# Float32 input projections, normalisation on GpSimd, and other PSUM banks for the output projections in a decoder layer

### What is the reference?

```python
x = x + self_attention(layernorm(x))          # causal, rotary, decay bias; Wqkv, Wo
x = x + cross_attention(layernorm(x), ctx)    # q from x, k and v from ctx; biases; W_o
x = x + down(silu(gate(layernorm(x))) * up(layernorm(x)))   # int weights / 127, hidden 384
```

### Which lines change?

Normalisation moves from VectorE to GpSimd (means and inverse deviations get two buffers), and the self, cross and context inputs are no longer split: they are turned and projected in float32, with the unsplit weights and without the factor 16. Only the FFN's input keeps its two float16 parts. The self output projection writes the cross projection's bank (5), the cross output projection the FFN's up bank (7), with the waits that this needs. Setup work on VectorE falls away or moves.

```diff
+        A.projection, B.projection = B.lin[:, 0:D], F.up[:, 0:D]
...
 # GpSimd
+            def normalize(n, lag, p):
+                t = later(p, lag)
+                pool.wait_ge(rstd_ready, index(t, 1))
+                pool.tensor_scalar(normed[n][:], x_of(p), moments[:, t.u, n, 0:1], rstd[:, t.u, n:n + 1], ALU.subtract, ALU.mult).then_inc(normed_ready[n], 1)
...
             def step(at):
-                split_context(at(3))
                 add_rotation(at(1))
                 inverse_deviation(at(0))
+                normalize_cross(at(3))
+                normalize_self(at(0))
                 split_low(at(1))
-                split_cross(at(3))
-                split_self(at(0))
                 hidden_low(at(7))
+                normalize_ffn(at(6))
                 cross_low(at(3))
                 split_ffn(at(6))
                 add_out_bias(at(4))
...
 # VectorE
-                dve.tensor_tensor(x_of(p), s.scores[:, 1, 0:D], x_of(p), ALU.add).then_inc(s.x_updated, 1)
+                dve.tensor_tensor(x_of(p), s.projection, x_of(p), ALU.add).then_inc(s.x_updated, 1)
...
                 maximum(A, at(2))
-                normalize(1, LAG_CROSS, at(3))
                 split_max(A, at(2))
                 ffn_gated(at(7))
-                normalize(0, 0, at(0))
                 invert(B, at(5))
                 scale_mixed(B, at(5))
                 ffn_hidden(at(7))
                 add_residual(B, at(5))
-                normalize(2, LAG_FFN, at(6))
                 add_qk_bias(at(3))
...
 # TensorE
-                turn_parts(A.lin, 0, split[0]).then_inc(A.inputs_turned, 1)
+                pe.transpose(A.lin[:, 0:TOK], normed[0][:], ident[:]).then_inc(A.inputs_turned, 1)
...
-                mm(A.lin[:, 0:3 * D], A.inputsT[:, 0, 0], w_self16[:, 0], True)
-                mm(A.lin[:, 0:3 * D], A.inputsT[:, 0, 0], w_self16[:, 1], False)
-                mm(A.lin[:, 0:3 * D], A.inputsT[:, 0, 1], w_self16[:, 0], False).then_inc(A.qkv_ready, 1)
+                mm(A.lin[:, 0:3 * D], A.inputsT[:, 0], w_self, True).then_inc(A.qkv_ready, 1)
...
-                for part_in, part_w in ((0, 0), (0, 1), (1, 0)):
-                    mm(B.lin[:, 0:D], B.inputsT[:, 0, part_in], w_cross16[:, part_w, 0:D], part_in + part_w == 0)
-                    last = mm(B.lin[:, D:3 * D], B.inputsT[:, 1, part_in], w_cross16[:, part_w, D:3 * D], False)
-                last.then_inc(B.qkv_ready, 1)
+                mm(B.lin[:, 0:D], B.inputsT[:, 0], w_cross[:, 0:D], True)
+                mm(B.lin[:, D:3 * D], B.inputsT[:, 1], w_cross[:, D:3 * D], False).then_inc(B.qkv_ready, 1)
...
             def scores(s, p):
                 pe.wait_ge(s.slots_turned[p.u], half_count(p, 16))
                 if p.first >= 1:
-                    pe.wait_ge(s.x_updated, index(p))
+                    pe.wait_ge(s.mixedT_ready, index(p))
...
-            def project(s, w, p):
-                pe.wait_ge(s.mixedT_ready, index(p, 1))
-                mm(s.scores[:, 1, 0:D], s.mixedT[:], w, True).then_inc(s.projected, 1)
+            def project_self(p):
+                pe.wait_ge(A.mixedT_ready, index(p, 1))
+                if p.first >= 1:
+                    pe.wait_ge(cross_qk_ready, index(p))
+                    pe.wait_ge(B.values_ready, index(p))
+                mm(A.projection, A.mixedT[:], w_self_out, True).then_inc(A.projected, 1)
+
+            def project_cross(p):
+                pe.wait_ge(B.mixedT_ready, index(p, 1))
+                if p.first >= 2:
+                    pe.wait_ge(F.hidden_ready, index(p, -1))
+                mm(B.projection, B.mixedT[:], w_cross_out, True).then_inc(B.projected, 1)
...
             def gate_up(p):
                 pe.wait_ge(F.inputT_ready, index(p, 1))
+                pe.wait_ge(B.x_updated, index(p, 1))
+                if p.first + 1 < PAIRS:
+                    pe.wait_ge(B.x_updated, index(p, 2))
```

More of the change, by code:

```diff
@@ L27 @@
 DEQUANT = 1.0 / 127.0
-W_SCALE = 16.0
 MASKED = -1e30
@@ L69, in constants @@
         "c_float": packed(F32, k[:, None] * freq[None, :], k[:, None], ones.reshape(128, 2 * 4 * DH)),
-        "c_half": np.eye(128, dtype=np.float16),
+        "c_eye": np.eye(128, dtype=np.float32),
         "c_bfloat": packed(BF16, np.eye(128), np.tile(future, (2, 8)), np.tile(np.eye(SEQ), (2, 8)), pick.reshape(128, 8 * SEQ)),
@@ L92, in build @@
         ones = c_float[:, DH // 2 + 1:].rearrange("p (i m) -> p i m", i=2)
+        ident = sb("ident", [128, 128])
         ident16 = sb("ident16", [128, 128], F16)
@@ L141, in build @@
         late_setup_done = sem("late_setup_done")
+        ident16_ready = sem("ident16_ready")
         dve_setup = sem("dve_setup")
@@ L150, in build @@
         stats = sb("stats", [128, 3, 6])
-        moments = sb("moments", [128, 3, 2])
+        moments = sb("moments", [128, 2, 3, 2])
         var_eps = sb("var_eps", [128, 3])
-        rstd = sb("rstd", [128, 3])
+        rstd = sb("rstd", [128, 2, 3])
         moments_ready = sem("moments_ready")
@@ L156, in build @@
         rstd_ready = sem("rstd_ready")
-        split_high = [sem(f"{n}_input_high") for n in ("self", "cross", "ffn", "context")]
-        split_done = [sem(f"{n}_input_split") for n in ("self", "cross", "ffn", "context")]
+        split_high = sem("ffn_input_high")
+        split_done = sem("ffn_input_split")
         normed_ready = [sem(f"{n}_normed_ready") for n in ("self", "cross", "ffn")]
         normed = [sb(f"{n}_normed", [128, D]) for n in ("self", "cross", "ffn")]
-        split = [sb(f"{n}_split", [128, 2, D], F16) for n in ("self", "cross", "ffn", "context")]
+        split = sb("ffn_split", [128, 2, D], F16)
         def attention_state(n, bank, score_bank):
@@ L165, in attention_state @@
             s.causal = n == "self"
-            s.cleared = self_cleared if s.causal else cross_cleared
             s.lin, s.scores = psum[:, bank, :], psum[:, score_bank:score_bank + 2, :]
-            s.inputsT = sb(f"{n}_inputsT", [128, 2, 2, TOK], F16)
+            s.inputsT = sb(f"{n}_inputsT", [128, 2, TOK])
             s.slots = sb(f"{n}_slots", [128, 2, 2, HEADS, SLOT], F16)
@@ L275, in _ @@
             sp.dma_start(w_both[:, 0:4 * D], a["w_both"][:, 0:4 * D]).then_inc(self_loaded, 16)
-            sp.dma_start(ident16[:], a["c_half"]).then_inc(self_loaded, 16)
+            sp.dma_start(ident[:], a["c_eye"]).then_inc(self_loaded, 16)
             sp.dma_start(x_chunk(X_FIRST, X_SECOND), x_d[:, X_FIRST:X_SECOND, :]).then_inc(x_second_loaded, 16)
@@ L282, in load_context @@
                 if p.first >= 2:
-                    sp.wait_ge(split_done[3], index(p, -1))
+                    sp.wait_ge(B.inputs_turned, index(p, -1))
                 sp.dma_start(context[:, p.u, :], a["ctx"][p.first * TOK:(p.first + 1) * TOK, :]).then_inc(context_loaded[p.u], 16)
@@ L323, in _, with turn_ident @@
             pool.memset(A.values[:], 0.0).then_inc(self_cleared, 1)
+            pool.memset(B.slots[:], 0.0)
+            pool.memset(B.values[:], 0.0).then_inc(cross_cleared, 1)
             pool.wait_ge(self_cleared, 1)
[L326 to L330, removed]
+            pool.wait_ge(cross_cleared, 1)
+            def turn_ident():
+                pool.wait_ge(self_loaded, 48)
+                pool.tensor_copy(ident16[:], ident[:]).then_inc(ident16_ready, 1)
             def inverse_deviation(t):
                 pool.wait_ge(moments_ready, index(t, 1))
-                pool.tensor_tensor(var_eps[:], moments[:, :, 1], eps[:].broadcast_to([128, 3]), ALU.add).then_inc(var_ready, 1)
+                pool.tensor_tensor(var_eps[:], moments[:, t.u, :, 1], eps[:].broadcast_to([128, 3]), ALU.add).then_inc(var_ready, 1)
                 pool.wait_ge(var_ready, index(t, 1))
-                pool.tensor_tensor(rstd[:], var_eps[:], minus_half[:].broadcast_to([128, 3]), ALU.pow).then_inc(rstd_ready, 1)
+                pool.tensor_tensor(rstd[:, t.u], var_eps[:], minus_half[:].broadcast_to([128, 3]), ALU.pow).then_inc(rstd_ready, 1)
             @for_live_pairs
@@ L354, in split_low, with normalize_self, normalize_cross, normalize_ffn @@
                 pool.tensor_tensor(A.slots[:, p.u, 1, :, 8:16], rot[:, 1], A.slots[:, p.u, 1, :, 0:8], ALU.subtract).then_inc(A.low_ready, 1)
-            def split_input(n, source, turned, p):
+            def normalize(n, lag, p):
+                t = later(p, lag)
+                pool.wait_ge(rstd_ready, index(t, 1))
+                pool.tensor_scalar(normed[n][:], x_of(p), moments[:, t.u, n, 0:1], rstd[:, t.u, n:n + 1], ALU.subtract, ALU.mult).then_inc(normed_ready[n], 1)
+            @for_live_pairs
+            def normalize_self(p):
                 if p.first >= 1:
[L360 to L363, removed]
+                    pool.wait_ge(A.inputs_turned, index(p))
+                normalize(0, 0, p)
             @for_live_pairs
-            def split_self(p):
-                pool.wait_ge(normed_ready[0], index(p, 1))
```

(143 more changed lines are left out.)

22 lines of the change are left out of this document (removed).

### Where does the old version spend its time?

The page is one execution under the profiler, slowest core; times in us unless marked ns, Lnnn a source line. Parts: engine busy times, 40 slices in busy tenths (PEclk is TensorE's granted clock), DMA queues, the critical chain, the costliest instruction groups (busy, mean ns, idle before and its releaser), DMA issues.

```text
span 773.2 us, 50041 instructions
## 1 busy us (share of the span) xinstructions
PE 651.5 (84%) x21698; PEld 489.7 (63%) x21698; DVE 648.3 (84%) x1721; ACT 498.2 (64%) x1478; POOL 515.6 (67%) x1113
## 2 busy tenths in 40 slices
PE   0567899889898989889889889989998989988873
PEld 0345666666676667666667666667666666666652
DVE  3448899998999989998899889988998999988753
ACT  1346767676776767676767667767676767676531
POOL 4356676776767776777677767776776677676533
PEclk9969999999999999999999999999999999999955
DMA  5553332433333333433343333443433342424110
GB/s 169 130 95 61 59 65 59 72 60 68 56 72 65 67 58 65 72 59 59 65 68 64 62 62 63 68 60 64 72 60 58 66 73 58 62 62 73 42 23 11
DMA packets 163404, 51.20 MB, mean 66 GB/s; under 512 B 137968, under 2 KB 162672, under 8 KB 163184
## 3 DMA queue, kind: packets, MB, share of 16 engines
q1 hardware_dynamic: 162320, 46.49, 34.0%
q10 hardware_dynamic: 864, 1.50, 0.6%
HBM read 10.22 MB, written 4.19 MB: 19 GB/s over the span
## 4 chain that ended last, share of the span: by engine, by line
PE 40%; POOL 18%; DVE 17%; issue 13%; ACT 9%; DVEq 2%; ACTq 1%; POOLq 0%
PE psum L755 33%; PE psum L762 7%; POOL rstd L337 5%; ACT cross_values L466 4%; POOL cross_split L363 3%; POOL self_slots L353 2%; POOL cross_split L361 2%; DVEq L634 2%; POOL self_slots L354 2%; DVE moments L636 2%; ACT self_inputsT L436 2%; DVE self_inv_sum L691 2%; DVE x_all L703 2%; DVE cross_qk L672 2%; ACT cross_slots L454 1%
## 5 line engine op out<-in xcount | busy, mean ns | idle before, releaser
L400 POOL TENSOR_TENSOR ffn_hidden<-ffn_hidden 128x384 f16<-128x384 f32 x64 | 58.7, 918 | 119.4 <-ACT ffn_hidden L518 119.4
L755 PE MATMUL psum<-self_stacked 32*64 32x64 f16 x4096 | 88.2, 195 | 4.6 <-issue 2.6
L755 PE MATMUL psum<-cross_stacked 32*64 32x64 f16 x4096 | 86.7, 195 | 3.3 <-issue 2.8
L501 ACT ACTIVATE cross_probs<-psum 128x1024 f32<-128x1024 f32 x64 | 65.5, 1023 | 37.1 <-PE psum L755 37.1
L755 PEld LDWEIGHTS psum<-cross_stacked 32*64 32x64 f16 x4096 | 66.4, 108 | 34.7 <-issue 34.3
L679 DVE TENSOR_REDUCE cross_neg_max<-psum 128x16 f32<-128x1024 f32 x64 | 78.4, 1225 | 5.7 <-PE psum L755 4.4
L679 DVE TENSOR_REDUCE self_neg_max<-psum 128x16 f32<-128x1024 f32 x64 | 78.3, 1224 | 4.9 <-PE psum L755 4.5
L501 ACT ACTIVATE self_probs<-psum 128x1024 f32<-128x1024 f32 x64 | 65.5, 1024 | 24.8 <-PE psum L755 24.8
L755 PEld LDWEIGHTS psum<-self_stacked 32*64 32x64 f16 x4096 | 67.2, 108 | 9.5 <-issue 5.5
L446 ACT ACTIVATE ffn_inputT<-psum 128x256 f16<-128x256 f16 x64 | 24.5, 383 | 75.0 <-PE psum L762 75.0
L691 DVE RECIPROCAL self_inv_sum<-psum 128x128 f32<-128x128 f32 x64 | 60.9, 951 | 11.7 <-PE psum L755 11.6
(11 more groups left out here) (128 smaller groups left out, 1892.9 us busy)
## 6 DMA issues: line engine op xcount, KB each, us to landing
context<-in_ctx SPq DMA_DIRECT2D x64, 64.0 KB, 2.3
out_x<-x_all SPq DMA_DIRECT2D x64, 64.0 KB, 2.0
x_all<-in_x SPq DMA_DIRECT2D x3, 896.0 KB, 6.0
self_stacked<-self_slots SPq DMA_TRANSPOSE x64, 3.5
cross_stacked<-cross_slots SPq DMA_TRANSPOSE x64, 3.4
x_all<-in_x SPq DMA_DIRECT2D x1, 832.0 KB, 12.0
w_int<-in_w_int ACTq DMA_DIRECT2D x1, 576.0 KB, 7.7
c_bfloat<-in_c_bfloat ACTq DMA_DIRECT2D x1, 416.0 KB, 5.5
```

The source lines that it names most:

```text
L400: pool.tensor_tensor(F.hidden16[:, 1], F.hidden[:], F.hidden16[:, 0], ALU.subtract).then_inc(F.hidden_low, 1)
L501: act.activation(s.probs[:].rearrange("p (b n) -> p b n", b=2), s.scores, ACT.Exp, scale=SCORE_SCALE if s.causal else SCORE_SCALE / W_SCAL ...
L755: return pe.matmul(o, lhsT, rhs, start=start, stop=True, skip_group_check=True)
```

### How fast was the old version?

| what | value |
|---|---|
| median of 3 runs | 775.99 us (775.78 to 777.4) |
| the profiled execution's own time | 775.03 us |
| its span in the trace | 773.2 us |
| TensorE busy (matmul) | 651.5 us, 84% |
| VectorE busy | 648.3 us, 84% |
| ScalarE busy | 498.2 us, 64% |
| GpSimd busy | 515.6 us, 67% |
| chain that ended last, by engine | PE 40%, POOL 18%, DVE 17%, issue 13%, ACT 9% |
| mean granted TensorE clock | 0.968 of full speed |

### What happened to the run time?

Run time went up by 5.0%.

The changed kernel takes 815.12 us (median of 4 runs, 809.07 to 820.27) against 776.05 us before (775.78 to 777.4): a ratio of 1.0497, 95% interval 1.042 to 1.0573. The change costs 39 us, or 5%.

A forecast was written before the change was run, and what follows sets the result against it. The prediction took a closely balanced loop through one step, set by its order of waits with no engine full, as the bound. It summed 776 + 19 (0.3 us over 64 steps) - 3 (start) = 792 us, range 765 to 808.

The forecast's parts named there:

- the self projection: TensorE's projection of the self input, now in float32: forecast to add 0.2 us to each step.
- the smaller eviction: Eviction of the self input, 128 columns instead of 256: forecast to give back 0.1 us a step.
- a branch that gets shorter: Normalisations and GpSimd splits up to TensorE's weight loads: forecast to shorten by some 0.5 us and stop binding.
- a branch without slack: From ScalarE's tanh through the cross mix and both projections: hardly any slack, forecast to grow by 0.5 us at most.
- The projection's delay: TensorE's cross output projection, waiting for ffn_hidden in the up bank: forecast to start about 0.2 us later.
- The cross projection in float32: TensorE's cross input projection, two float32 passes instead of six float16 passes: forecast at 0.2 us more per step.
- the 0.5 us "at most": Growth from one cross exponential to the next: 0.2 + 0.2 + 0.2 - 0.1 us, as an upper limit.
- part of it is taken up elsewhere: Claim that other places in the step absorb some growth, so 0.3 us over 64 steps, 19 us, was taken.
- The start: The kernel's beginning, without weight splits: forecast to save about 3 us.
- The other side: Split and normalisation branch alone binds, earlier TensorE absorbs the wait: 0.3 us a step won, near 757 us; faster 0.22.

### Why the direction was right and the size wrong

**What costs the 39 us.** The main cause is that the cross output projection now writes the FFN's up bank and so waits for ffn_hidden, the VectorE instruction that reads that bank last: with that one projection put back into the score bank, the changed kernel took 779.95 us instead of 815.12 us, and its commonest step fell from 11.44 to 10.94 us. The projection starts 5.43 us after the cross exponential instead of 4.88 us. TensorE works through its instructions in order, so its wait (0.56 us on average between 200 and 690 us) also delays the cross input projection behind it, then cross_qk, ScalarE's cross parts and values, the eviction of the self input, the self projection, and the next cross exponential, which releases the tanh from which the next ffn_hidden follows. The loop closes on itself, and no slack in it takes anything up.

The float32 products stand on the same loop: with the two input projections run as three float16 products each, and the banks left as changed, the kernel took 794.8 us, 20 us less. The two shares come to more than 39 us because the change also takes something out of the loop: 0.55 us for the bank and 0.38 us for the products, less 0.24 us for the normalisation and splits ahead of the projection and 0.11 us for the smaller eviction, make 0.58 us, against 0.57 us measured.

**The branch that would bind.** The prediction set a branch that gets shorter (normalisation and splits) against a branch without slack (tanh, reciprocal, cross mix, projection, ScalarE, self projection), and took the second. This was right. In the kernel before, the two were nearly level: the chain ran over GpSimd's inverse deviations in 48 of the 64 steps, and the cross mix was ready only 0.05 us before TensorE came to the projection. After the change it runs over them in 4 steps (GpSimd's share of the chain fell from 18% to 4%), and over ffn_hidden, on the second branch, in 54; the step is 0.57 us longer.

**The terms of the sum.** The projection's delay was put at 0.2 us and is 0.31 us: the normalisation's place came free as expected (ffn_hidden ends 0.25 us earlier in the step), but TensorE starts 0.15 us behind the end of ffn_hidden (408.33 to 408.48), where the prediction let it start at once. With the bank put back it starts 0.06 us behind the cross mix (408.73 to 408.79). The cross projection in float32 was put at 0.2 us and costs 0.13 us to cross_qk; the self projection was put at 0.2 us and costs 0.25 us; the smaller eviction gives back the 0.1 us expected (0.11). With rounding that is the 0.57 us measured, close to the 0.5 us "at most" of the prediction. With the input projections run again as three float16 products, the step fell by 0.39 us (11.44 to 11.05 us), the 0.13 and 0.25 us of this sum.

**The step that failed.** The prediction added its terms up to 0.5 us a step and then wrote "part of it is taken up elsewhere, so I take 0.3 us", without naming a place with slack. Nothing was taken up: the measured terms add up to the 0.57 us by which the step grew. 63 distances between cross exponentials times 0.57 us are 35.9 us, where the prediction had 64 times 0.3, or 19 us. These 17 us are most of the 23 us between the 792 us forecast and the 815 us measured; with the 0.5 us of its own sum the forecast would have been 776 + 32 - 3 = 805 us. The second miss is smaller: it counted no change of clock. In nine steps TensorE's granted clock fell from 2.4 to 1.2 GHz right behind the wait for ffn_hidden, and each of these steps is about 1 us longer than the others; disturbances of all kinds (all that the 63 distances differ from the commonest size, longer and shorter ones netted) add 8.8 us after and 3.0 us before, so 5.8 us. The start is 4.4 us shorter (first cross exponential at 57.57 instead of 61.92 us), where 3 us were expected, and the end 1.0 us longer (787.04 to 811.6 us against 749.68 to 773.2 us). The sum 35.9 + 5.8 - 4.4 + 1.0 = 38.3 us is, but for rounding, the difference of the two spans (811.6 - 773.2 = 38.4 us).

**The other side.** The prediction's way to a faster kernel was that TensorE, arriving earlier, absorbs the new wait. TensorE did arrive earlier, but an early arrival only makes the wait longer (0.78 us in one step, 0.21 us in another, both 11.44 us long), because its end is set by VectorE's ffn_hidden.

**What float32 and GpSimd's normalisation are worth by themselves.** With the cross bank put back (the self bank stays moved) they come to 779.95 us, a ratio of 1.0053 (1.0019 to 1.0087) to the kernel before. In that run the step is 10.94 us: the projection starts 0.24 us earlier than before (4.88 instead of 5.12 us), the float32 products add 0.16 and 0.26 us, the eviction gives back 0.11 us. VectorE is busy 68 us less in that run (579.8 against 648.3 us), and the time is 4 us longer: its load as a whole did not set the step.

### What carries over to other kernels?

Before an output is moved to another PSUM bank, look up in one step who still reads that bank and when that reader ends; if the reader stands on the cycle that sets the step, and the writer on an engine that works in order, the whole delay is paid in every step. A wait that is added to such a cycle is counted in full unless the trace shows slack at a later point of the same cycle. Work taken off an engine that is 84% busy is worth only what the binding cycle contains of it: here 0.3 us of the 1.1 us of normalisations in a step.

### What did the runs show of the hardware?

TensorE's wait for ffn_hidden, 0.56 us on average, was followed in nine of the changed kernel's steps by a stretch at 1.2 GHz, though TensorE was busy 89 to 91 of each 100 us from 100 to 700 us, about as in the kernel before, where the clock stayed at 2.4 GHz. With the cross bank put back, and with it the wait gone, the clock stayed at 2.4 GHz too. Why most steps escape is not settled here.

With the cross bank moved in the kernel before, VectorE's normalisation of 128 columns in float32 took 1.06 instead of 0.34 us when GpSimd's 0.91 us subtraction started 0.06 us behind it. When GpSimd started 0.18 us behind it, still during the normalisation, VectorE took 0.34 us and GpSimd 0.93 us. The longer time shows as a longer instruction, not as idle time before it.

A float32 product of 128 by 384 columns took 0.91 us, three float16 products of that size 0.66 us. The Trainium skill, "FP8 and Floating Point Precision", section "TensorE Precision Notes", counts four passes for true float32; 0.91 against 0.66 us is 1.38 times as long, near four passes against three.

On GpSimd a normalisation (subtract, multiply, 128 columns in float32) took 0.79 to 0.80 us, on VectorE 0.34 to 0.45 us.
